# Cell sums of a vision block: token tiles as moving operand in four column groups of TensorE

**Profiler page.** One profiled execution on the slowest core, in us unless ns is written; L12 is line 12 of the kernel. 1 busy time (PEld: TensorE's weight loads), 2 busy tenths in 40 slices (PEclk: granted clock), 3 DMA queues, 4 the chain that ended last, 5 costly groups with the idle time before them and its releaser, 6 DMA issues.

```text
span 467.6 us, 14037 instructions
## 1 busy us (share of the span) xinstructions
PE 457.2 (98%) x5742; PEld 330.4 (71%) x5742; DVE 406.7 (87%) x1094; ACT 340.1 (73%) x323; POOL 155.5 (33%) x297
## 2 busy tenths in 40 slices
PE   9899999999999999999999999999999999999996
PEld 5778766776777876776787876766666656666665
DVE  6687899879899989988899898978999888998886
ACT  1035348787978768778877768778978877999983
POOL 4153137530350882140360742140370840111100
PEclk9999999999999999999999999999999999999999
DMA  8749029053210246034200241025200322342100
GB/s 244 226 156 236 21 33 172 19 94 63 46 32 4 53 53 140 18 70 87 46 18 18 55 52 37 18 55 103 43 21 19 55 50 37 41 64 52 28 18 21
DMA packets 65324, 30.63 MB, mean 66 GB/s; under 512 B 63230, under 2 KB 63366, under 8 KB 64869
## 3 DMA queue, kind: packets, MB, share of 16 engines
q1 hardware_dynamic: 64146, 27.45, 28.7%
q10 hardware_dynamic: 1114, 2.29, 1.5%
HBM read 12.33 MB, written 4.82 MB: 37 GB/s over the span
## 4 chain that ended last, share of the span: by engine, by line
PE 70%; DVE 17%; ACT 5%; issue 4%; POOL 3%; DMA 1%; SPq 0%; DVEq 0%; ACTq 0%; POOLq 0%
PE ps L1451 20%; PE ps L1481 18%; PE ps L1486 8%; PE ps L1457 5%; DVE xt L1128 3%; PE ps L1309 3%; PE ps L1294 3%; DVE hl L1112 3%; PE ps L1271 3%; ACT h L778 3%; PE ps L1473 2%; PE ps L1389 2%; DMA xt<-xtok 1%; DVE xs L1023 1%; DVE st L997 1%
## 5 line engine op out<-in xcount | busy, mean ns | idle before, releaser
L778 ACT ACTIVATE h<-ps 128x1536 f32<-128x1536 f32 (+1 forms) x100 | 142.4, 1425 | 56.0 <-PE ps L1457 55.6
L1112 DVE TENSOR_TENSOR hl<-h,hh 128x1536 f16<-128x1536 f32 (+1 forms) x91 | 160.9, 1773 | 7.2 <-issue 6.9
L786 ACT CAST hh<-h 128x1536 f16<-128x1536 f32 (+1 forms) x91 | 133.3, 1465 | 2.9
L1128 DVE SCALAR_TENSOR_TENSOR xt<-ps,gl,xt 128x96 f32<-128x96 f32 (+1 forms) x400 | 99.8, 309 | 22.6 <-PE ps L1486 17.5
L548 POOL TENSOR_TENSOR x<-xs,x 128x384 f16<-128x384 f32 (+1 forms) x28 | 35.2, 1256 | 217.8 <-ACT x L743 217.8
L1481 PE MATMUL ps<-w_hi,hh 128*128 128x96 f16 x1092 | 104.5, 207 | 0.0
L1481 PE MATMUL ps<-w_lo,hh 128*128 128x96 f16 x1092 | 103.8, 206 | 0.0
L1481 PEld LDWEIGHTS ps<-w_hi,hh 128*128 128x128 f16 x1092 | 92.7, 98 | 11.0 <-issue 7.2
L1481 PEld LDWEIGHTS ps<-w_lo,hh 128*128 128x128 f16 x1092 | 94.1, 98 | 0.0
L1451 PE MATMUL ps<-xhl,w_b 128*128 128x512 f16 (+1 forms) x336 | 85.9, 352 | 0.0
L1451 PE MATMUL ps<-xhl,w_a 128*128 128x512 f16 (+1 forms) x336 | 85.7, 353 | 0.0
(11 more groups left out here) (169 smaller groups left out, 557.0 us busy)
## 6 DMA issues: line engine op xcount, KB each, us to landing
xch<-x SPq DMA_DIRECT2D x4, 1176.0 KB, 10.5
out<-xt SPq DMA_DIRECT2D x24, 192.0 KB, 2.3
xt<-xtok SPq DMA_DIRECT2D x4, 663.0 KB, 12.0
xt<-xtok SPq DMA_DIRECT2D x4, 612.0 KB, 9.3
h<-w ACTq DMA_DIRECT2D x2, 570.0 KB
h<-w ACTq DMA_DIRECT2D x1, 576.0 KB
xhl<-x SPq DMA_TRANSPOSE x28, 3.7
wqkv_sb<-wqkv ACTq DMA_DIRECT2D x1, 228.0 KB
```

The lines of the kernel that those rows point to most:

```text
L778: act.activation(h32[:, i % 3, :, 0:width(i)], z, ACT.Gelu, scale=1.0 / WS).then_inc(S["h_ready"], 1)
L786: act.copy(hh[:, i % 3, :, 0:width(i)], h32[:, i % 3, :, 0:width(i)]).then_inc(S["hh_ready"], 1)
L1112: dve.tensor_tensor(hl[:, i % 2, :, 0:n], h32[:, i % 3, :, 0:n], hh[:, i % 3, :, 0:n], ALU.subtract).then_inc(S["hl_ready"], 1)
L1128: ins = dve.scalar_tensor_tensor(out=xt[0:n, b, t, 0:C], in0=ps[0:n, sum_bank(i), j * C:(j + 1) * C], scalar=gl[0:n, b % 2, t, e:e + 1], i ...
```

**Starting point.**

| | before |
|---|---|
| time, median of 3 runs | 469.71 us (469.58 to 469.73) |
| span of the profiled execution | 467.6 us |
| TensorE matmul busy | 457.2 us, 98% |
| TensorE weight load busy | 330.4 us, 71% |
| VectorE busy | 406.7 us, 87% |
| ScalarE busy | 340.1 us, 73% |
| GpSimd busy | 155.5 us, 33% |
| TensorE on the chain that ended last | 70% |

**Task.**

```python
xs = (x - mean_c(x)) / sqrt(var_c(x) + 1e-6)           # per pixel, over 96 channels
sf = xs.reshape(B, C, 7, 8, 7, 8).mean(axis=(3, 5))    # cell means: (4, 96, 7, 7)
sf9 = unfold3(sf)                                      # nine neighbours of each cell
aff = softmax(einsum('bnpc,bnck->bnpk', pix, sf9) * C ** -0.5)
sft = fold3(einsum('bnpc,bnpk->bnck', pix, aff)) / (fold3(aff.sum(2)) + 1e-12)
# attention over the 49 cells, projection, back to pixels by aff, residual
# then t + sum over the top 2 of 4 experts of gate * (gelu(n(t) @ w1 + b1) @ w2 + b2)
```

**Modification.** The operands of the cell sums change places. Each token tile now has 32 columns of weights, of which two hold 1/deviation of its cells and the others are zero, and the tile's 102 columns (96 channels, four places for gate logits, the deviation and minus twice the mean) move. Tile t writes partitions 32 (t mod 4) to 32 (t mod 4) + 31 of one PSUM bank and is summed there with the tiles of its group. ScalarE halves the last column, then copies the sums with that as bias, which centres them. One product with a constant 0/1 matrix (`spread`, loaded by a DMA of its own) turns them to channels by 9 x 9 grid. The four visits of an image become one: for image 1 it is spread over seven places in the head, for images 2 and 3 it stands whole ahead of the first layer in slot 18.

```diff
-CELL_COPIES, LOGIT_COPIES = 40, 4
+LOGIT_COPIES = 4
...
+    spread = np.zeros((128, NP))
+    for n in range(N):
+        t, c = divmod(n, 2)
+        spread[t % 4 * ZONE + t // 4 * 2 + c, (n // G + 1) * GP + n % G + 1] = 1.0
...
-        cellw = sb("cellw", [PT, T, 2])
+        cellw = sb("cellw", [PT, GP * (4 * ZONE + 2)])
+        cells_sb = sb("cells_sb", [128, C])
+        half_mean = sb("half_mean", [128, 1])
+        spread_sb = sb("spread_sb", [128, NP])
...
+        def cell_weight(t):
+            return cellw[:, t * ZONE:(t + 1) * ZONE]
+
+        def set_cell_weights(engine, rstd):
+
+            last = T // 4
+            wide = cellw[:].rearrange("p (j q) -> p j q", q=4 * ZONE + 2)[:, :, 0:4 * ZONE].rearrange(
+                "p j (g n) -> p j g n", g=4)[:, :, :, 0:2]
+            engine.tensor_tensor(wide[:, last, 0, :], rstd[:, T - 1:T].to_broadcast([PT, 2]), onehot, ALU.mult)
+            return engine.tensor_tensor(
+                wide[:, 0:last, :, :], rstd[:, 0:T - 1].rearrange("p (j g) -> p j g", g=4).unsqueeze(3).to_broadcast(
+                    [PT, last, 4, 2]), onehot.unsqueeze(1).unsqueeze(1).to_broadcast([PT, last, 4, 2]), ALU.mult)
...
-        first = ([(0, "SF", k) for k in range(4)] + [(0, "CEN", 0)] + [(0, "LOG", k) for k in range(4)]
+        first = ([(0, "SF", 0), (0, "CEN", 0)] + [(0, "LOG", k) for k in range(4)]
...
-        then = {(0, "QKV", 0): [((1, "SF", 0), 0, 0, 2)], (0, "SCO", 0): [((1, "SF", 0), 0, 1, 2)],
-                (0, "HEA", 0): [((1, "SF", 1), 1, 0, 2)], (0, "HET", 0): [((1, "SF", 1), 1, 1, 2)],
-                (0, "PRO", 1): [((1, "SF", 2), 0, 0, 2)], (0, "PIX", 2): [((1, "SF", 2), 0, 1, 2)],
-                (0, "PIX", 3): [((1, "SF", 3), 1, 0, 1)], (0, "PIX", 4): [((1, "CEN", 0), 0, 0, 1), ((1, "LOG", 0), Y, 0, 1)],
-                (0, "PIX", 6): [((1, "LOG", 1), SIDE, 0, 1)]}
+        then = {v: [((1, "SF", 0), 0, n, 7)] for n, v in enumerate((
+            (0, "QKV", 0), (0, "SCO", 0), (0, "HEA", 0), (0, "HET", 0), (0, "PRO", 1), (0, "PIX", 2), (0, "PIX", 3)))}
+        then.update({(0, "PIX", 4): [((1, "CEN", 0), 1, 0, 1), ((1, "LOG", 0), Y, 0, 1)],
+                     (0, "PIX", 6): [((1, "LOG", 1), SIDE, 0, 1)]})
...
-        TABLE = {**EARLY, (12, 0): (2, "SF", 0), (14, 0): (2, "SF", 1), (16, 0): (2, "SF", 2), (18, 0): (2, "SF", 3),
-                 (18, 1): (2, "CEN", 0), (19, 0): (2, "LOG", 0), (20, 0): (2, "LOG", 1), (21, 0): (2, "LOG", 2),
+        TABLE = {**EARLY, (18, 0): (2, "SF", 0), (18, 1): (2, "CEN", 0), (19, 0): (2, "LOG", 0), (20, 0): (2, "LOG", 1), (21, 0): (2, "LOG", 2),
                  (22, 0): (2, "LOG", 3)}
...
-        BETWEEN_PRODUCTS = ("SF", "LOG")
+        BETWEEN_PRODUCTS = ("LOG",)
...
             load_channels(0)
+            sp.dma_start(spread_sb[:], spread).then_inc(S["spread_in"], 16)
             load_tokens(1)
...
-            def cells_summed(b, k):
-                bank = opened((b, "SF", k))
-                rows = slice(1 + 2 * k, 1 + min(G, 2 * k + 2))
-                act.copy(sg[:].rearrange("p (i j) -> p i j", j=GP)[:, rows, 1:G + 1],
-                         bank[0:C, 0:G * (rows.stop - rows.start)].rearrange("p (i j) -> p i j", j=G)
-                         ).then_inc(S["side_act"], 1)
+            def cells_summed(b):
+                bank = opened((b, "SF", 0))
+                act.activation(half_mean[:], bank[:, CE + 1:CE + 2], ACT.Copy, scale=0.5).then_inc(S["cells_halved"], 1)
+                act.wait_ge(S["cells_halved"], b + 1)
+                act.activation(cells_sb[:], bank[:, 0:C], ACT.Identity, bias=half_mean[:]).then_inc(S["side_act"], 1)
...
-                dve.tensor_tensor(cellw[:], per_token(rstd, 2), onehot.unsqueeze(1).to_broadcast([PT, T, 2]),
-                                  ALU.mult).then_inc(S["cell_ready"], 1)
+                set_cell_weights(dve, rstd).then_inc(S["cell_ready"], 1)
...
-                for j in share(len(row_tiles(k)), part, parts):
-                    t = row_tiles(k)[j]
-                    n = tokens_of(t)
-                    copies = CELL_COPIES if b < 2 else 1
-                    ins = pe.matmul(place(v)[0:C, 2 * j:2 * j + 2 * copies].rearrange("p (r c) -> p r c", c=2),
-                                    xt[0:n, b, t, 0:C], cellw[0:n, t, :].unsqueeze(1).to_broadcast([n, copies, 2]),
-                                    start=True, stop=True, skip_group_check=True)
+                for t in share(T, part, parts):
+                    g = t % 4 * ZONE
+                    ins = pe.matmul(place(v)[g:g + ZONE, 0:XC], cell_weight(t), xt[:, b, t, :], start=(t < 4),
+                                    stop=(t + 4 >= T), skip_group_check=True)
...
             def centre_cells(b):
-                pe.wait_ge(S["side_act"], reads_up_to((b, "SF", 3)))
+                pe.wait_ge(S["side_act"], reads_up_to((b, "SF", 0)))
+                if b == 0:
+                    pe.wait_ge(S["spread_in"], 16)
                 o = bank((b, "CEN", 0))
-                pe.matmul(o[0:C, 0:NP], centring, sg[:], start=True, stop=True).then_inc(S["side_done"], 1)
+                pe.matmul(o[0:C, 0:NP], cells_sb[:], spread_sb[:], start=True, stop=True).then_inc(S["side_done"], 1)
```

More of the change, by code:

```diff
@@ L147, in constants, with build @@
     near = np.tile(np.concatenate([near, np.zeros((G, E))], axis=1), (1, G))
-    return (table.astype(np.float32), row.astype(np.float32), cells.astype(np.float32), near.astype(np.float32))
-def build(nc, x, xtok, table, inner, cells, near, wqkv, wproj, bproj, projx, gate_w, gate_b, w1, b1, w2, b2, out):
+    spread = np.zeros((128, NP))
+    for n in range(N):
+        t, c = divmod(n, 2)
+        spread[t % 4 * ZONE + t // 4 * 2 + c, (n // G + 1) * GP + n % G + 1] = 1.0
+    return (table.astype(np.float32), row.astype(np.float32), cells.astype(np.float32), near.astype(np.float32),
+            spread.astype(np.float32))
+def build(nc, x, xtok, table, inner, cells, near, spread, wqkv, wproj, bproj, projx, gate_w, gate_b, w1, b1, w2, b2, out):
     with ExitStack() as ctx:
@@ L209, in build @@
         seedp = sb("seedp", [PT, T])
-        sg = sb("sg", [C, NP])
         sfw = sb("sfw", [XR, G, NLOG])
@@ L272, in build @@
         names = """
-            tab_in small_in gatew_in weights_in w1_in near_in cells_in xa_in0 xa_in1 xa_in2 xa_in3
+            tab_in spread_in small_in gatew_in weights_in w1_in near_in cells_in xa_in0 xa_in1 xa_in2 xa_in3
             xb_in0 xb_in1 xb_in2 xb_in3
@@ L276, in build @@
             turned aff_turned zeros_set pool_set ident16_set gatew_done gatew_set w1_taken w1_moved w_hi weights_set
-            cell_ready stats_done pixels_done shifted exp_ready scale_ready aff_ready affr_ready gate_tanh
+            cell_ready cells_halved stats_done pixels_done shifted exp_ready scale_ready aff_ready affr_ready gate_tanh
             aff_hi aff_lo prob_tanh prob_ready so_hi so_mid norm_ready xs_ready xhi_ready xlo_third xlo_ready
@@ L343, in build @@
         FILL = {(0, "CEN", 0): 4, (0, "LOG", 0): 1, (0, "LOG", 1): 1, (0, "LOG", 2): 1, (0, "LOG", 3): 9,
-                (0, "SFT", 0): 5, (0, "AFT", 0): 1, (0, "AFT", 1): 1, (0, "PRT", 0): 5, (0, "HET", 0): 1, (0, "PRO", 1): 6, (0, "PIX", 3): 2, (1, "SF", 3): 3,
+                (0, "SFT", 0): 5, (0, "AFT", 0): 1, (0, "AFT", 1): 1, (0, "PRT", 0): 5, (0, "HET", 0): 1, (0, "PRO", 1): 6, (0, "PIX", 3): 2, (1, "SF", 0): 3,
                 (1, "CEN", 0): 5, (1, "LOG", 0): 2, (0, "PIX", 5): 4, (0, "PIX", 6): 4, (1, "LOG", 1): 4}
@@ L569, in deviation @@
                 pool.wait_ge(S["tab_in"], 16)
[L570 to L573, removed]
+                pool.wait_ge(S["side_done"], number[(b - 1, "SF", 0)] + 1)
+                set_cell_weights(pool, rstd).then_inc(S["cell_ready"], 1)
             def pixel_deviation(b, k):
@@ L753, in side_read @@
                 if kind == "SF":
-                    cells_summed(b, k)
+                    cells_summed(b)
                 elif kind == "CEN":
@@ L786, in hidden_high @@
                 act.copy(hh[:, i % 3, :, 0:width(i)], h32[:, i % 3, :, 0:width(i)]).then_inc(S["hh_ready"], 1)
-            for k in range(4):
-                cells_summed(0, k)
+            cells_summed(0)
             cells_centred(0)
@@ L799, in _ @@
             first_attention()
-            cells_summed(1, 0)
             affinities_turned(0, 2)
@@ L804, in _ @@
             heads_turned(0)
-            cells_summed(1, 1)
             affinities_turned(0, 3)
@@ L810, in _ @@
             act.activation(scrap[:, 5:6], scrap[:, 0:1], ACT.Gelu)
-            for k in range(2, 4):
-                cells_summed(1, k)
+            cells_summed(1)
             cells_centred(1)
@@ L1133, in add_expert @@
                 ins.then_inc(S["sum_done"], 1)
-            for n, what in enumerate((scrap[:], sg[:], b2_hl[:], affr[:], xch[:, IMG:])):
+            for n, what in enumerate((scrap[:], cellw[:], b2_hl[:], affr[:], xch[:, IMG:])):
```

(23 more changed lines are left out.)

**Outcome.** Change in run time: -0.95%.

| | before | after |
|---|---|---|
| time, median of 4 runs | 469.72 us (469.58 to 470.10) | 465.33 us (464.36 to 465.77) |
| span of the profiled execution | 467.6 us | 463.9 us |
| TensorE matmul busy | 457.2 us | 451.5 us |
| TensorE weight load busy | 330.4 us | 317.3 us |
| VectorE busy | 406.7 us | 406.2 us |

The ratio is 0.9905, with a 95% interval of 0.9893 to 0.9916: 4.4 us faster. The granted clock of TensorE is 0.9 of full speed (its 2.4 GHz level) or more in all 40 slices of both profiles, 0.999 over the span after.

What follows compares the result with a forecast made beforehand. The prediction took TensorE to set the end where the change acts. The head's 1.9 us plus 1.0 us for images 2 and 3 made 2.9 us gained, so 466.8 us, between 464.2 and 469.8 us.

Steps and rivals of the forecast that it cites:

- records in different column groups of TensorE overlapping: Cell sums: whether groups overlap decides; with overlap 2.3 us per image, one after another 4.7 us and no gain.
- The strongest way to the other side: All cell-sum records one after another at 0.094 us: 475.4 us; slower by over 0.2% was given 0.14.
- The price of a record: Cell sums on TensorE: 0.046 us for each of 50 records, 2.3 us per image.
- 0.1 us for the switch to narrow weights and back: Cell sums on TensorE: an estimated 0.1 us for changing to narrow weights and back.
- The head's 1.9 us: Head, image 0: sums fall from 4.61 to 2.3 us, about 0.4 us is given back, 1.9 us gained.
- Image 1's sums: Head: image 1's cell sums fill waits for other engines, so they gain nothing.
- The slots' 0.5 us an image: First-layer slots, images 2 and 3: sums cost 2.4 us instead of 2.9 us, 0.5 us gained each.

**Why the prediction was right, and which of its sizes were not.**

**The prediction staked the gain on records in different column groups of TensorE overlapping; that was right, and it is the main cause.** It was read from logit tiles split in two halves of the columns, whose four records were said to begin about 0.05 us apart. In the trace they began in two pairs (21.09 and 21.10 us, 21.25 and 21.26 us) with 0.2 us from the record before and to the one behind, so that the four took 0.37 us: the row shows that the halves overlap, but no price as low as 0.05 us. In the changed kernel the 50 records of an image's cell sums take 1.34 to 1.39 us, with twelve under way at once, where the old ones took 4.61 us in the head. With the same records ordered so that neighbours share a group, three were under way at once; the 50 took 3.53 to 3.59 us, and the kernel 472.17 us in place of 465.33 us: 6.8 us hang on the order, more than the whole gain of 4.4 us. The strongest way to the other side that the prediction named, all records one after another, is nearly this case: the change would have been a loss (1.0056 of before), though 2.5 us and not 5.7 us. The Trainium skill, TensorE: Matmul & The Clock Gate, Part 3 (Packing small matmuls), says that outputs at different 32-partition slices run concurrently, and gives 2.38 times for three tiles of 512 columns; the runs here agree, with 3.53 / 1.34 = 2.6 times for four groups and 102 columns.

**The price of a record was too high.** 0.046 us was taken, 0.027 us measured. Within one group a record starts every 0.087 us; in the changed kernel four start in that time, one of each group, 0.022 us apiece, and the first and last records of a visit make it 0.027 us. The prediction's price is about half of 0.087 us, what two groups would give. Its 0.1 us for the switch to narrow weights and back stood on no row, but came out: the first layer takes 1.40 us right behind the sums, in place of 1.29 us.

**The head's 1.9 us came out by luck, as misses cancel.** TensorE saved 3.2 us there, not 2.3 us. Given back were 0.6 us, not 0.4 us: the sums began 0.28 us later, and from their end to the logits it took 1.75 us in place of 1.47 us. So the logits began 2.66 us earlier. But VectorE takes the statistics of image 1 ahead of the logits, and their tokens landed at 19.45 us; that wait was not in the sum, and the chain of waits now leads through it. Where the next big product of the head begins (the sums by affinity, 28.89 us before and 27.24 us after), 1.65 us were left. Image 1's sums, which the prediction put at nothing because they would fill waits for other engines, were not free: five of their seven visits, 3.31 us, were on the chain of waits before, two, 0.61 us, after. The stretch that holds them gave another 0.3 us, so that by the first slots 1.93 us were gained. What the landing cost shows beside other executions (all in us; slot 1 of image 0 begins with its bias product):

| kernel | cell sums begin | statistics of the second part begin | slot 1 begins | from the sums to slot 1 |
|---|---|---|---|---|
| changed | 14.46 | 19.45 | 70.43 | 55.97 |
| changed, 0/1 matrix loaded twice | 14.76 | 18.50 | 69.66 | 54.90 |
| changed, four tiles for images 2 and 3 | 14.24 | 17.71 | 69.23 | 54.99 |
| before | 14.18 | 18.10 | 72.36 | 58.18 |
| before, two operations for GpSimd's weights | 13.99 | 19.39 | 72.20 | 58.21 |

The landing at 18.50 us was early enough, and one at 17.71 us gave no more; the one at 19.45 us cost about 1 us. Before, it did not matter, as VectorE waited for TensorE's logits anyway. That this is also why the changed kernel's runs scatter more (464.36 to 465.77 us in four, the kernel before 469.20 to 470.10 us in 17) is argued, not shown. Its profiled execution, 465.72 us, is one of the two slower of four.

**The slots' 0.5 us an image was nearly right, 0.37 us, with both terms wrong: luck again.** The prediction took all 2.9 us that the old sums held TensorE as their cost. From the bias product of slot 11 to that of slot 18 image 0 took 28.19 us before; image 2, with no sums there, took 26.37 us. The old sums cost 1.8 us, not 2.9 us. The rest was hidden, because without sums VectorE sets the pace of slots 13 to 16. The chain of waits shows it, here in the kernel with the sums ordered by group, whose slots hold no sums at this point:

```profile
132.28 0.89 DVE xt L1139 x4
133.17 1.67 DVE hl L1123
134.83 0.49 DVE xt L999
...
135.53 0.45 DVE st L1008 x3
...
136.00 0.97 DVE xt L1139 x4
```

One turn of that chain is 3.8 us. In the changed kernel the chain leads through TensorE at this place, but VectorE is busy there too, for 3.78 of the 3.81 us of a slot. The old sums, in every second slot, partly filled the time in which TensorE had to wait: slots of 4.47 us and 3.51 us took turns. The new sums stand in one place: 27.82 us for the same stretch, 1.45 us above image 2, not the 2.4 us of the sum, against 1.34 us of records. Nothing of them is hidden; with 21 of 25 tiles left out that slot fell by 1.04 us and the kernel to 463.50 us, in part by its head.

**One step was missing: GpSimd.** Its weights for the next images now take two operations instead of one, which puts off its 1.3 us product of affinities by 0.2 us. Before, that product began while VectorE normalised tokens, and the fourth of the four operations took 1.33 us; after, it began when the fourth was under way, and that took 0.33 us. This shortened slot 3 of image 0 by 0.9 us. In slot 3 of image 1 the later product reached further into another operation of VectorE (2.42 us in place of 2.14 us), and the slot grew by 0.3 us. Put into the old kernel alone, the two operations gave 469.13 us against 469.66 us, a ratio of 0.9990 (0.9981 to 0.9999). So about 0.5 us of the 4.4 us is an accident of alignment. The Trainium skill, SBUF — State Buffer, section "SBUF: two separate sides", says that VectorE in some modes and GpSimd lock a shared pair of ports for a whole instruction; the trace agrees, as the 1.33 us of that fourth operation end 0.06 us after GpSimd's product of 1.33 us. No run here shows the mode in which VectorE ran.

In all: 2.9 us forecast, 4.4 us measured. In the profiled executions, whose difference is 3.7 us, 1.9 us is the head, 0.6 us GpSimd, 0.7 us the slots; of the rest, 0.25 us came in slot 19 of image 0 (4.79 us to 4.54 us) and was not followed up. That the remaining 0.7 us between 3.7 us and 4.4 us is the late landing of this execution is argued, not shown.

**What to carry to other kernels.**

Float32 products with few result columns, like these, are worth trying the other way round, with the few columns as weights and neighbours in different column groups; here the order of the groups was the point, not the narrow weights. Before pricing work that is taken off TensorE, look for the same stretch without it in the same trace: where another engine sets the pace there, only a part comes back. Ask also what the next engine waits for once the work is gone: here it was a load. A move of 0.2 us on GpSimd can shift the time by more than that where it shares a stretch with VectorE.

**What the runs showed of the hardware.**

- Records of 32 columns of weights and 102 moving float32 columns start 0.087 us apart within one column group, as the projections do (32 columns of weights, 100 moving, 0.086 us). With neighbours in four column groups in turn, four start in that time, and 50 take 1.34 to 1.39 us.
- An operation of VectorE on 128 x 95 float32 that takes 0.32 us took 1.33 us when it began 0.07 us after a product of GpSimd of 1.33 us. A difference of VectorE on 128 x 1536 that takes 1.75 us took 2.14 us and 2.42 us, the longer the more of such a product ran beside it.
- The statistics that wait for the second part of image 1's tokens began between 17.7 and 19.7 us in the six kernels profiled here, 18.1 and 19.4 us in the two without the new load; a head that hangs on that landing is no steadier than that.
